# First half of a Mamba and feed-forward layer: dt columns joined to the gate projection and computed first, running sums spread over partitions through DRAM

### What does this kernel compute?

```python
x = x + attn(layernorm(x), ...)      # Mamba2 block: 1024 inner, 16 heads of 64, state 128, chunks of 128
x = x + ffn(layernorm(x), ...)       # ternary weights, squared ReLU, hidden 2048

# inside attn
zxbcdt = u @ in_proj_w.T                                   # z 1024 | xBC 1280 | dt 16 columns
xBC = silu(conv_b + sum(conv_w[:, k] * xp[:, k:k + L, :] for k in range(4)))
dt = softplus(dt_raw + dt_bias);  A = -exp(A_log)
A_cs = cumsum(dt * A)                                      # inside each chunk of 128 tokens
Lmat = where(causal, exp(A_cs[i] - A_cs[j]), 0)            # for each head
y = ((C B^T) * Lmat * dt_j) @ x                            # inside the chunk
states = einsum(dt * exp(A_cs[-1] - A_cs), B, x)           # carried from chunk to chunk
y = y + (C @ state) * exp(A_cs) + x * D
y = y * silu(z)
y = y * rsqrt(mean(y * y) + eps) * norm_w
return y @ out_proj_w.T
```

### What was edited?

The weight columns are laid out as dt, z, x, so that dt and z together are 1040 columns. They are projected in three column groups of 348, 348 and 344 for each chunk, six instead of four, and the first group of each chunk, which holds dt, goes first of all. The separate projection of dt, its bias pass and its transposes are gone. The two banks `ps_b` join `ps_x`, which becomes four banks. The running sums are made once, not transposed, in `ps_t`. SyncE stores them to a small DRAM tensor `acs` in the order chunk, head, token (the token is the partition in SBUF, so that a run of the store is one element of 4 bytes), and loads each chunk's 2048 numbers back into all 128 partitions of `e_buf`, 1 MB for each chunk. ScalarE then computes the exponents in place. The order of all four engines is new. `x`, `y` and the second half are handled as before.

```diff
+NXB = 4
...
-Z0, X0, DT0 = 0, DI, W_ZX
+DT0, Z0, X0 = 0, HEADS, HEADS + DI
+Z_COLS = [(0, 348), (348, 348), (696, 344)]
+Z_ORDER = [(0, 0), (1, 0), (0, 1), (1, 1), (0, 2), (1, 2)]
+NZ = len(Z_ORDER)
...
-        X_ORDER = ([("x", i) for i in range(PAIRS)] + [("dt", 0)] + [("z", i) for i in range(CH * G2)]
-                   + [("cum", 0)] + [("xT", i) for i in range(PAIRS)])
+        X_ORDER = [("z", 0), ("z", 1), ("x", 0), ("x", 1), ("x", 2), ("x", 3), ("x", 4), ("z", 2), ("z", 3),
+                   ("xT", 0), ("z", 4), ("xT", 1), ("z", 5), ("xT", 2), ("xT", 3), ("xT", 4)]
         NX = len(X_ORDER)
-        X_FREED = {"dt": dt_vT, "x": tap_ready, "cum": cum_ready, "z": z_copied, "xT": x_tok_ready}
+        X_FREED = {"x": tap_ready, "z": z_copied, "xT": x_tok_ready}
+
         def x_bank(u, use):
-            return ps_x[(u.b * NX + X_ORDER.index(use)) % 2]
+            return ps_x[X_ORDER.index(use) % NXB]
...
+                def store_acs(u):
+                    wait(sp, cum_ready, u, 1)
+                    wait(sp, e_loaded[1], u.back(2), 16)
+                    sp.dma_start(acs[u.b].rearrange("c h p -> p c h"), cum[:, u.b, 0, :, :],
+                                 allow_slow_non_contiguous=True).then_inc(acs_stored[u.b].sem, 16)
+
+                def spread_acs(u, c):
+                    if c == 0:
+                        sp.wait_ge(acs_stored[u.b].sem, (u.it + 1) * 16)
+                    wait(sp, intra_ps, u.back(1), (c + 1) * NQ)
+                    sp.dma_start(e_buf[:, c].rearrange("p q h t -> p (q h t)"),
+                                 acs[u.b, c].rearrange("h p -> (h p)").partition_broadcast(P)
+                                 ).then_inc(e_loaded[c].sem, 16)
+
                 def step(u):
+                    n = u.ahead(1)
                     load(u.ahead(2))
+                    spread_acs(u, 1)
+                    if n.exists():
+                        store_acs(n)
+                        spread_acs(n, 0)
                     for c in range(CH):
                         wait(sp, y_ready, u, c + 1)
                         sp.dma_start(yg_v[u.b, u.it, c], y[:, c, :]).then_inc(y_stored[c].sem, 16)
 
+                store_acs(Unit(0, 0))
+                spread_acs(Unit(0, 0), 0)
...
                 def cumulate(u):
 
-                    x_free(u, ("cum", 0))
+                    wait(pe, lo_ready, u, CH)
                     wait(pe, a_ready, u, 1)
-                    bank = x_bank(u, ("cum", 0))
                     a_u = a[:, u.b, :, :].rearrange("p c h -> p (c h)")
-                    pe.matmul(bank[:, 0:CH * HEADS], tri[:, :], a_u, start=True, stop=True)
-                    pe.matmul(bank[:, 32:32 + CH * HEADS], ones[:, :], a_u, start=True, stop=True)
-                    for c in range(CH):
-                        ins = pe.matmul(bank[0:HEADS, (c + 1) * P:(c + 2) * P], a[:, u.b, c, :], tri[:, :],
-                                        start=True, stop=True)
-                    ins.then_inc(cum_ps.sem, 1)
+                    pe.matmul(ps_t[:, 0:CH * HEADS], tri[:, :], a_u, start=True, stop=True)
+                    pe.matmul(ps_t[:, 32:32 + CH * HEADS], ones[:, :], a_u, start=True, stop=True
+                              ).then_inc(cum_ps.sem, 1)
 
                 def project_z(u, i):
                     x_free(u, ("z", i))
-                    c, g = divmod(i, G2)
-                    mm3(pe, x_bank(u, ("z", i))[:, :], xn_parts(c * P, P),
-                        w_parts(Z0 + g * 512, 512)).then_inc(z_ps.sem, 1)
+                    if i == 0:
+                        wait(pe, lo_ready, u, CH)
+                    c, g = Z_ORDER[i]
+                    c0, n = Z_COLS[g]
+                    mm3(pe, x_bank(u, ("z", i))[:, 0:n], xn_parts(c * P, P),
+                        w_parts(DT0 + c0, n)).then_inc(z_ps.sem, 1)
...
-                    next_x(0)
-                    broadcast(u, 2)
-                    broadcast(u, 3)
-                    next_x(1)
-                    broadcast(u, 4)
-                    next_x(2)
-                    broadcast(u, 5)
                     off_diagonal(u, 0, 0)
-                    next_x(3)
-                    broadcast(u, 6)
                     off_diagonal(u, 0, 1)
                     intra(u, 0, 0)
                     intra(u, 0, 1)
-                    broadcast(u, 7)
+                    next_z(0)
+                    next_z(1)
                     new_state(u, 0, 0)
-                    next_x(4)
+                    next_x(0)
                     new_state(u, 0, 1)
-                    if more:
-                        project_dt(n)
                     intra(u, 0, 2)
                     intra(u, 0, 3)
-                    next_z(0)
+                    next_x(1)
                     c_dot_b(u, 1)
-                    next_z(1)
-                    if more:
-                        transpose_dt(n)
-                    next_z(2)
+                    next_x(2)
+                    if more:
+                        cumulate(n)
                     off_diagonal(u, 1, 0)
                     off_diagonal(u, 1, 1)
-                    next_z(3)
+                    next_x(3)
                     intra(u, 1, 0)
                     intra(u, 1, 1)
-                    if more:
-                        cumulate(n)
-                    transpose_xn(n.ahead(1), 0)
+                    next_x(4)
                     new_state(u, 1, 0)
                     new_state(u, 1, 1)
+                    next_z(2)
+                    next_z(3)
                     next_turned(0)
+                    next_z(4)
                     next_turned(1)
+                    next_z(5)
+                    transpose_xn(n.ahead(1), 0)
                     intra(u, 1, 2)
+                    next_turned(2)
+                    intra(u, 1, 3)
+                    next_turned(3)
                     transpose_xn(n.ahead(1), 1)
-                    intra(u, 1, 3)
-                    next_turned(2)
-                    next_turned(3)
-                    broadcast(n, 0)
-                    broadcast(n, 1)
                     next_turned(4)
                     c_dot_b(n, 0)
...
-                def decay_exponent(u, pair):
-
-
+                    wait(act, z_copied, u, NZ)
+                    act.activation(zs[:, u.b, :, HEADS:], zs[:, u.b, :, HEADS:], ACT.Silu).then_inc(zs_ready.sem, 1)
+
+                def decay(u, c, q):
                     if not u.exists():
                         return
-                    q = pair // 2
-                    wait(act, bc_ps, u, pair + 1)
-
-                    wait(act, intra_ps, u.back(1), NQ + q + 1)
-                    for h in range(2):
-                        head = 2 * pair + h
-                        for c in range(CH):
-                            o = h * TOK + c * P
-                            ins = act.activation(e_buf[:, c, q, head % QUAD, :],
-                                                 ps_b[pair % 2][:, o:o + P], ACT.Relu,
-                                                 bias=cum[:, u.b, 0, c, head:head + 1], scale=-1.0)
+                    wait(act, e_loaded[c], u, 16)
+                    for h in range(QUAD):
+                        head = q * QUAD + h
+                        ins = act.activation(e_buf[:, c, q, h, :], e_buf[:, c, q, h, :], ACT.Relu,
+                                             bias=cum[:, u.b, 0, c, head:head + 1], scale=-1.0)
                     ins.then_inc(seg_ready.sem, 1)
-
-                def decay_exp(u, c, q):
-                    if not u.exists():
-                        return
-                    wait(act, seg_ready, u, 2 * q + 2)
+                    wait(act, seg_ready, u, c * NQ + q + 1)
                     act.activation(e_buf[:, c, q], e_buf[:, c, q], ACT.Exp, scale=-1.0
                                    ).then_inc(e_ready.sem, 1)
 
                 def step(u):
                     n = u.ahead(1)
                     more = n.exists()
-                    if more:
+                    decay(u, 0, 2)
+                    decay(u, 0, 3)
+                    if more:
+                        z_copy(n, 0)
+                    decay(u, 1, 0)
+                    if more:
+                        z_copy(n, 1)
+                    decay(u, 1, 1)
+                    if more:
+                        softplus_exp(n)
                         raw_copy(n, 0)
-                    decay_exponent(u, 2)
-                    decay_exponent(u, 3)
-                    decay_exp(u, 0, 1)
-                    if more:
+                    decay(u, 1, 2)
+                    decay(u, 1, 3)
+                    if more:
+                        softplus_log(n)
                         raw_copy(n, 1)
-                    decay_exponent(u, 4)
-                    if more:
+                    silu_z(u)
+                    if more:
+                        silu_x(n, 0)
                         raw_copy(n, 2)
-                    decay_exponent(u, 5)
```

(257 more changed lines are left out.)

69 lines of the change are left out of this document (11 added, 58 removed).

### Where does the old version spend its time?

How to read it: one execution, slowest core, us unless ns; L and a number is a source line. 1 busy time by engine, 2 the same in 40 slices (tenths; PEclk the granted TensorE clock), 3 DMA queues, 4 the chain that set the end, 5 groups by cost and what they waited for, 6 DMA issues and landing times. The chain is left out here.

```text
span 3218.4 us, 55416 instructions
## 1 busy us (share of the span) xinstructions
PE 3125.1 (97%) x19320; PEld 2670.9 (83%) x19320; DVE 2251.5 (70%) x4300; ACT 1703.1 (53%) x3515; POOL 256.5 (8%) x260
## 2 busy tenths in 40 slices
PE   5999999999999999999967999999999999999999
PEld 5888888888888888888736888898888889888888
DVE  5898889888889888898866545554554555555454
ACT  4777777777777777777752322332333233233323
POOL 0111011011011110110100000000000000000000
PEclk9999999999999999999988999999999999999999
DMA  2010010010010100100041110111011011101100
GB/s 81 22 39 32 28 40 26 33 40 27 33 39 20 40 27 33 40 26 33 27 147 53 53 53 29 49 52 45 33 52 52 29 49 52 52 30 49 52 29 24
DMA packets 53585, 134.27 MB, mean 42 GB/s; under 512 B 8000, under 2 KB 8384, under 8 KB 52432
## 3 DMA queue, kind: packets, MB, share of 16 engines
q1 hardware_dynamic: 53472, 133.10, 11.6%
HBM read 82.75 MB, written 50.33 MB: 41 GB/s over the span
## 5 line engine op out<-in xcount | busy, mean ns | idle before, releaser
L1432 PE MATMUL q<-x2T_hi,fc 128*128 128x256 f32 x2048 | 519.2, 287 | 1.7 <-DVE zl L1594 1.0
L1433 PE MATMUL q<-x2T_lo,fc 128*128 128x256 f32 x2048 | 507.7, 281 | 0.0
L1444 PE MATMUL q<-proj,r_hi 128*128 128x512 f32 x1024 | 407.1, 398 | 0.0
L1444 PE MATMUL q<-proj,r_lo 128*128 128x512 f32 x1024 | 404.9, 395 | 0.0
L884 DVE SCALAR_TENSOR_TENSOR acc<-raw,cw,acc 128x256 f32<-128x256 f32 x960 | 393.3, 478 | 10.6 <-ACT acc L656 8.1
L109 PE MATMUL ps_x<-xnT_hi,w_hi 128*128 128x256 f32 x1280 | 392.7, 307 | 1.4 <-DVE xnT_lo L825 1.4
L1432 PEld LDWEIGHTS q<-x2T_hi,fc 128*128 128x128 f32 x2048 | 387.9, 189 | 2.4 <-DVE zl L1594 1.4
L1433 PEld LDWEIGHTS q<-x2T_lo,fc 128*128 128x128 f32 x2048 | 388.3, 190 | 0.0
L109 PE MATMUL ps_x<-xnT_hi,w_lo 128*128 128x256 f32 x1280 | 360.1, 281 | 0.0
L109 PE MATMUL ps_x<-xnT_lo,w_hi 128*128 128x256 f32 x1280 | 359.8, 281 | 0.0
L1490 ACT ACTIVATE x2T_hi<-q 128x512 fp32r<-128x512 f32 x64 | 34.9, 596 | 565.1 <-PE q L1413 565.1
(11 more groups left out here) (180 smaller groups left out, 6553.7 us busy)
## 6 DMA issues: line engine op xcount, KB each, us to landing
gated_dram<-y SPq DMA_DIRECT2D x64, 512.0 KB, 2.7
y_in<-gated_dram SPq DMA_DIRECT2D x32, 1024.0 KB, 6.1
x_in<-x_dram SPq DMA_DIRECT2D x32, 512.0 KB, 4.0
x<-x_dram SPq DMA_DIRECT2D x32, 512.0 KB, 3.7
out_dram<-o_buf SPq DMA_DIRECT2D x64, 256.0 KB, 2.1
w_raw<-w_in_dram SPq DMA_DIRECT2D x4, 1160.0 KB, 8.8
fc_src<-w_fc_dram SPq DMA_DIRECT2D x4, 1024.0 KB, 7.6
proj_src<-w_proj_dram SPq DMA_DIRECT2D x4, 1024.0 KB, 16.1
```

The costliest lines, as they stand in the source:

```text
L1432: pe.matmul(dst, w, xnT_hi[:, k, :], start=(k == 0), stop=False)
L1433: pe.matmul(dst, w, xnT_lo[:, k, :], start=False, stop=False)
L1444: ins = pe.matmul(ps_d[c][:, :], t[:, f, c * P:(c + 1) * P], proj[:, f, :], start=(f == 0 and t is r_hi), stop=(f == MF - 1 and t is r_lo))
```

### How long did it take before?

| | |
|---|---|
| time, median of 3 runs | 3216.3 us |
| the profiled execution | span 3218.4 us, 55416 instructions |
| PE (TensorE matmul) busy | 3125.1 us, 97% |
| PEld (weight load) busy | 2670.9 us, 83% |
| DVE (VectorE) busy | 2251.5 us, 70% |
| ACT (ScalarE) busy | 1703.1 us, 53% |
| first half | up to about 1540 us of the span |
| second half | from about 1660 us; the stretch between holds its setup |
| DMA, mean over the span | 42 GB/s |
| load of `y_in`, 1024 KB, issue to landing | median 6.1 us, x32 |
| store of a chunk of `y`, 512 KB, issue to landing | median 2.7 us, x64 |

### Did it help?

New time over old: 1.1145, so slower.

The changed kernel takes 3585.4 us, the median of 4 runs (3582.35 to 3586.18), beside 3216.5 us before: 1.1145 times the time, 95% interval 1.1129 to 1.1161. The profiled execution spans 3584.4 us. The loss lies in the first half: the loads of `x_in`, one for each unit, come 49.22 us apart before (28 intervals from 124.87 to 1503.10) and 61.45 us apart after (27 intervals from 192.31 to 1851.56). 32 times 12.2 us is 391 us, a little over the 369 us lost.

What follows compares the result with a forecast made beforehand. In the first half TensorE (44.6 us a unit after the change), with VectorE close at 43.3, was to give 46 us a unit: 3.5 us times 32, some 110 us saved, so 3105 us, range 3050 to 3300.

Steps and rivals of the forecast that it cites:

- The saving on TensorE: First half: spreading, dt projection and transposes go, two column groups come; net some 5 us a unit, leaving 44.6 us.
- VectorE's 43.3 us: First half: VectorE loses only about 1.3 us of small passes from 44.6 us a unit, which leaves 43.3.
- The step that failed: First half: from TensorE's 44.6 us and VectorE's 43.3 us a unit, it expected units of 46 us.
- VectorE's waits at the step's start: First half: waits that no reordering removes, a reason why TensorE would not quite stay the bound at 44.6 us.
- The adverse case: Sums' DRAM round trip: slow store, 26 us, trip 34 us, units 55 us or more, about 3390 us; slower overall 0.29.
- the 5 to 8 us that were forecast: Store of the sums to DRAM: its 4096 runs of 4 bytes, taken as light, take 5 to 8 us.
- the 17 us allowed for it: Store and load of the sums: some 17 us between cum_copy, about 25 us into the step, and first decay, about 42.

### Why was the prediction wrong?

The forecast was 3105 us, in a range of 3050 to 3300, and the kernel took 3585 us instead of 3216. The main cause is the new order of the engines' instructions. At the start of a step TensorE comes at once to products whose operands VectorE has still to make, and at its end to the transposes of an input that VectorE normalises late, and no projection stands in between to fill the time. Moving work in the program alone, with every operation and every transfer kept, took 308 of the 369 us back (3585.4 to 3277.6 us): 199 us with the next unit's first projections put ahead of TensorE's first products, 50 us more with VectorE's statistics and normalisation earlier, and 59 us more with ScalarE's copies ahead of two of its SiLUs. And the order of the step's start alone, put into the kernel before, cost 305 us there (3520.6 beside 3216.0 us).

**The saving on TensorE was right in kind, but it cannot be read off the total.** The prediction took some 5 us a unit off TensorE, for the spreading matmuls, the dt projection and the transposes, less the extra column groups, and left 44.6 us. With these three moves the loads of `x_in`, one for each unit, come 51.4 us apart (26 intervals from 223.56 to 1560.38) and TensorE is busy for 90% of that, which is 46 us, at a granted clock of 0.96. In the changed kernel it is busy for 50.7 us a unit, of which an estimated 6.9 us are the half clock's (below), so its work at full clock is some 44 us, as forecast. VectorE's 43.3 us came true as well: 43.7 us. The matmuls of 344 columns at full clock start 0.16 us apart, as their columns said (those of 512 start 0.23 us apart).

**The step that failed is the one from the engines' sums to 46 us a unit.** The prediction set 44.6 us of TensorE beside 43.3 us of VectorE and allowed 1.4 us over the larger for VectorE's waits at the step's start, and nothing for TensorE's own waits, as if the order did not matter. A unit took 61.45 us. In the kernel before, TensorE had the projections of three pairs of x tiles and the spreading between them at the head of the step, about 10 us of matmuls (713.6 to 724.2), while VectorE finished the last unit, masked C.B, scaled the inputs and masked the first decay. The changed kernel puts those products first. The trace after shows TensorE idle for 2.8 and 3.4 us there and for 4.6 us before the transposes at the end: 10.7 us in each unit. The diff showed the new order, and the trace of the kernel before gives the times:

```profile
713.64 0.36 PE L109 MATMUL ps_x<-xnT_hi,w_hi 128*128 128x256 f32 x1
715.76 0.28 DVE L902 TENSOR_TENSOR cbm<-ps_y,tri 128x128 f32<-128x128 f32 x1
720.63 0.68 DVE L924 TENSOR_TENSOR e_buf<-e_buf,cbm 128x512 f32<-128x512 f32 x1
```

TensorE begins the step's projections at 713.6, VectorE masks C.B at 715.8 and has the first decay masked at 721.3. Products put first, with 2 us of work that can run in between, would stand for the rest of these 7.7 us, some 6 us; the two were not laid side by side. With the order of the step's start alone put into the kernel before, TensorE stood for 5.5 us there, and a unit grew by 9.8 us.

**The second term that was missing is the clock.** During the idle time at the step's start the granted clock fell to 0.50, its level of 1.2 GHz instead of 2.4, and stayed there for the first 8 us of work: sixteen intra-chunk matmuls took 3.4 us instead of 1.7, and the 24 matmuls of the first two groups took 5.9 us where 0.16 us each would be 3.8. At the end of the step 6.2 us of work ran at a clock of 0.51, so that half of it, some 3.1 us, was the clock's. That makes an estimated 6.9 us a unit, and TensorE was busy for 50.7 us with less work than the 48.9 us of before. Idle time of 10.7 us and this, less a saving of 5 us, come to 12.6 us, beside the 12.2 us by which a unit grew. The start's share of it, 6.1 us idle and 3.8 us of clock, agrees with the 9.8 us that the same order cost in the kernel before. The Trainium skill, "TensorE: Matmul & The Clock Gate", Part 1, says that the clock is throttled by default and that activity releases it; the trace agrees, with 0.50 behind the waits and 1.00 through the 24 us of unbroken work.

**The adverse case named the wrong cause.** It had the round trip of the sums set the step, at 34 us (its own terms, 26 us for the store and 6 for the load, make 32). The store of 4096 single elements did take 17 us, far more than the 5 to 8 us that were forecast, and with the load the trip is 23 us, more than the 17 us allowed for it. Yet with the store and its wait taken away the kernel still took 3578 us, and with the first two of the moves 3332 instead of 3337 us. In steps of 53 us and more the trip is hidden. With three moves, in steps of 51.4 us, the load lands some 0.4 us before ScalarE first needs it. Whether the trip would bind in shorter steps was not tried. The Trainium skill, "DMA: Bandwidth & Descriptors", Rules for kernel authors, says that a last dimension that is not contiguous becomes one descriptor for each element; the trace agrees: without the store the packets under 512 B fell from 140720 to 9136, which is 4112 a unit for 4096 elements.

**What stays open.** With three moves the kernel is still 62 us slower than before. Its trace shows TensorE waiting for VectorE at four places (50 us in 500, 5.1 us a unit), where TensorE of the kernel before hardly waits at all (3.9 us in 500), and VectorE busy for 86% of the time. Beside the 44.6 us of the forecast a unit of 51.4 us is these 5.1 us and an estimated 2 us of half clock. The end of the step was mended only in part: the earlier normalisation took the wait before the transposes from 33.7 to 2.9 us in 500, but 39 us of other waits came, and the kernel took 3337 us where 3080 to 3200 were expected. How far a better order would go, and whether the change can win at all, was not tried, nor was what the 1 MB loads cost by themselves; they are in every run with moves. The runs with moves were timed once each; their differences (50 us and more) are far larger than the spread of the kernel before or after (8 and 4 us over all its runs). The 7 us and 4 us that leaving out the round trip gave are not clear of that spread.

### What carries over to other kernels?

In this hand-pipelined kernel the bounding engine was busy for 99% of its time, and that rested on the order of its instructions: taking 10% of its work away, in another order, made the kernel 11% slower. Before costing such a change by sums, go through the new order at the ends of a step: for each operand that another engine makes, note when it can be ready and how much independent work stands ahead of its first use. Count a wait on TensorE with the half-clock time behind it, here 3 to 4 us at each end of a step.

### What did the hardware show?

A store of 4096 elements of 4 bytes, 16 KB in all, took 17.0 us to land, while a load of 1 MB that puts half of these numbers, 8 KB, on all 128 partitions took 6.3 us. The store held SyncE's queue for only 0.37 us. That suggests that the 8.0 us of the `cb` load in the kernel before, which also moves single elements, was mostly not the price of issuing such a transfer, though one is a store and the other a load. The other stores of the kernel (512 KB of `y`) went from 2.7 to 4.5 us in landing, and back to 2.6 us when the store of the sums was left out and the 1 MB loads kept. The store of the sums has landed before they start, so it does not slow them directly: of the two in a unit, the one issued 0.6 us behind a 1 MB load took 6.9 us (at 734.99) and the one 10 us later 2.9 us. Without the round trip no store of `y` is issued right behind such a load.
